# Order of ring and last-pair pieces at the end, and an earlier slot for pair 1's x, in an attention and ternary feed-forward layer

### Which function is being tuned?

```python
x = layernorm(x + attn(x))              # one head of 128, no mask in time, 4096 x 4096 scores
x = layernorm(x + ffn(x))

def ffn(x):                              # 1024 -> 4096 -> 1024
    gate = silu(bitlinear(x, w_gate))
    up = bitlinear(x, w_up)
    return bitlinear(gate * up, w_down)

def bitlinear(x, w):
    sx = 127 / clip(max|x| per row, 1e-5)
    sw = 1 / clip(mean|w|, 1e-5)
    xq = clip(round(x * sx), -128, 127) / sx
    wq = clip(round(w * sw), -1, 1) / sw
    return xq @ wq.T
```

### Which lines change?

After the loop over the pairs, the nine ring pieces of pair 14 that are left are issued one behind the other, and then pieces 8 to 21 of the last pair; before, one of each kind was issued in turn. In pair 0, the steps that make pair 1's x are moved to earlier slots: the power for the normalisation on GpSimd (ahead of the third `w_shift` of group 1), the normalisation on ScalarE (end of group 1), the maximum, the scale and the two roundings on VectorE, and the two transposes in SyncE's order.

```diff
--- before.py
+++ after.py
@@ -542,9 +542,9 @@
                     if (g, i) == (2, 3) and p + 1 < NP:
                         x_spill(p + 1, 0)
                         x_spill(p + 1, 1)
-                    if (g, i) == (3, 0) and p + 1 < NP:
+                    if (g, i) == ((3, 0) if p else (2, 4)) and p + 1 < NP:
                         turn_x(p + 1, 0)
-                    if (g, i) == (3, 3) and p + 1 < NP:
+                    if (g, i) == ((3, 3) if p else (3, 0)) and p + 1 < NP:
                         turn_x(p + 1, 1)
                     if (g, i) == ((3, 4) if p < P0 else (3, 3)) and p >= 2:
                         store(p - 2)
@@ -573,12 +573,9 @@
                     for c in PIECE_AT.get((p, g, i), ()):
                         d_piece(c)
                         n_d = c + 1
-        n_z = 8
         for c in range(n_d, 28 * (NP - 1)):
             d_piece(c)
-            d_last(n_z)
-            n_z += 1
-        for j in range(n_z, 22):
+        for j in range(8, 22):
             d_last(j)
         for c in range(28 * NP - DR, 28 * NP):
             d_piece(c)
@@ -776,7 +773,7 @@
                     g_third(((2, 1), (2, 2), (2, 3), (3, 0)).index((p, g)))
                 if g == 1 and p >= 2:
                     h_sums(p - 1)
-                if g == 2 and p + 1 < NP:
+                if g == 2 and 1 <= p and p + 1 < NP:
                     rstd(0)
                 if g == 2 and p == 1:
                     h_sums(0)
@@ -789,6 +786,8 @@
                 if g == 3 and p + 1 < NP and p + 1 >= P0:
                     x_sums(p + 1)
                 for n, k in enumerate(KG.get((p, g), ())):
+                    if (p, g, n) == (0, 1, 2):
+                        rstd(0)
                     w_shift(ND1 + 2 * k)
                     if n >= 1:
                         k_sums(k - 1)
@@ -1146,13 +1145,13 @@
             elif (g, n) == (1, 0) and q >= 0:
                 down_rest(q)
             if r < NP:
-                if (g, n) == (2, 0 if p else 1):
+                if (g, n) == (2, 0):
                     pre_max()
-                if (g, n) == (2, 2):
+                if (g, n) == (2, 2 if p else 1):
                     pre_scale(r)
-                if (g, n) == (2, 3):
+                if (g, n) == (2, 3 if p else 2):
                     pre_xf(r, 0)
-                if (g, n) == (3, 0):
+                if (g, n) == ((3, 0) if p else (2, 4)):
                     pre_xf(r, 1)
             if d >= 0 and (g, n) == ((3, 1), (2, 3), (2, 2))[min(d, 2)]:
                 down_11(d)
@@ -1461,7 +1460,7 @@
                             d_copy(p - 1, g - 2)
                         if (p, g, j) == (2, 3, 3):
                             d_copy(1, 2)
-                        if (g, j) == (2, min(p, 1)):
+                        if (g, j) == ((1, 3), (2, 1), (2, 1))[p]:
                             norm(0, xp, "xa")
                         if j == 1 and g == 3 and p >= 2:
                             norm(1, xr, "ov")
```

### What does the profiler show before the change?

One profiled execution on the slowest core, in us unless ns is written; L12 is line 12 of the kernel. 1 busy time (PEld: TensorE's weight loads), 2 busy tenths in 40 slices (PEclk: granted clock), 3 DMA queues, 4 the chain that ended last, 5 costly groups with the idle time before them and its releaser, 6 DMA issues.

```text
span 1682.8 us, 26203 instructions; the slowest of 8 cores (1649.3 to 1682.8 us)
## 1 busy us (share of the span) xinstructions
PE 1606.6 (95%) x7094; PEld 802.8 (48%) x7094; DVE 1194.3 (71%) x1831; ACT 690.4 (41%) x930; POOL 684.8 (41%) x621
## 2 busy tenths in 40 slices
PE   6999999999799999999999999999999999999986
PEld 4766566654344444444444444444444444444442
DVE  2388877756889786676776867677767768676554
ACT  1278788887731122223333232333233332323241
POOL 1255699426659643232415243232324152322310
PEclk9888988889999999999999999999999999999998
DMA  9989299966988797989898989899898979898973
GB/s 299 301 279 318 90 286 299 295 202 190 285 208 206 180 233 183 226 211 236 205 250 217 239 208 228 220 243 238 209 249 197 254 209 243 208 231 243 222 198 116
DMA packets 303068, 385.15 MB, mean 229 GB/s; under 512 B 175952, under 2 KB 200400, under 8 KB 302032
## 3 DMA queue, kind: packets, MB, share of 16 engines
q1 hardware_dynamic: 300768, 365.12, 82.9%
q0 software_dynamic: 2160, 18.35, 3.4%
HBM read 297.40 MB, written 46.14 MB: 204 GB/s over the span
## 4 chain that ended last, share of the span: by engine, by line
PE 79%; DMA 5%; DVE 5%; issue 4%; ACT 3%; SPq 2%; POOL 1%; DVEq 0%; ACTq 0%; POOLq 0%
PE ps_y L1731 20%; PE ps_a L1789 18%; PE ps_m L1758 15%; PE ps_a L1758 7%; PE ps_m L1528 4%; PE ps_y L1613 3%; PE ps_a L1647 3%; PE ps_y L1625 3%; DMA dring<-dwd 2%; PE ps_a L1747 2%; DMA xts<-xT 1%; DMA out<-xr 1%; DVE mpar L837 1%; PE ps_a L1580 1%; PE ps_y L1808 1%
## 5 line engine op out<-in xcount | busy, mean ns | idle before, releaser
L1758 PE MATMUL ps_m<-wu,xqA 128*128 128x512 fp8e4 x1360 | 345.2, 383 | 1.6 <-DVE h L1011 1.6
L1433 ACT COPY sgb<-ps_a 128x512 f32<-128x512 f32 x156 | 91.5, 586 | 472.0 <-PE ps_a L1789 471.9
L1731 PE MATMUL ps_y<-dring,hs 128*128 128x512 fp8e4 x960 | 249.1, 381 | 12.7 <-DMA dring<-dwd 12.5
L702 POOL TENSOR_TENSOR hs<-hqT 128x512 f16<-128x512 f16 x60 | 67.3, 1155 | 412.1 <-DMA hqT<-hf 379.3
L837 DVE TENSOR_REDUCE mpar<-ps_m 128x1 f32<-128x512 f32 x256 | 167.8, 685 | 89.4 <-PE ps_m L1528 86.2
L1026 DVE TENSOR_TENSOR sgb<-ps_a,sgb 128x512 f32<-128x512 f32 x156 | 107.3, 688 | 151.1 <-ACT sgb L1433 110.8
L1758 PEld LDWEIGHTS ps_m<-wu,xqA 128*128 128x128 f16 x1360 | 132.8, 99 | 165.6 <-issue 10.9
L1731 PE MATMUL ps_y<-dring,hqT 128*128 128x512 fp8e4 x716 | 184.3, 380 | 5.2 <-DVE xr L1031 5.2
L1426 ACT ACTIVATE sgb<-sgb,sgu 128x512 f32<-128x512 f32 x156 | 112.7, 723 | 165.7 <-DVE sgb L1026 165.7
L1758 PE MATMUL ps_a<-wu,xqA 128*128 128x512 fp8e4 x688 | 172.9, 380 | 1.5 <-DVE h L1011 1.5
L1016 DVE TENSOR_REDUCE hmx<-h 128x1 f32<-128x1024 f32 x128 | 156.1, 1220 | 13.2
(11 more groups left out here) (178 smaller groups left out, 2639.3 us busy)
## 6 DMA issues: line engine op xcount, KB each, us to landing
dring<-dwd SPq DMA_DIRECT2D x425, 256.0 KB, 5.5
tring<-tgd SPq DMA_DIRECT2D x52, 768.0 KB, 6.9
wst<-wdT SPq DMA_DIRECT2D x52, 512.0 KB, 6.7
wst<-wgT SPq DMA_DIRECT2D x48, 512.0 KB, 5.9
wst<-wuT SPq DMA_DIRECT2D x48, 512.0 KB, 6.0
xp<-x SPq DMA_DIRECT2D x32, 512.0 KB, 11.4
x1d<-xp SPq DMA_DIRECT2D x32, 512.0 KB, 6.1
xr<-x1d SPq DMA_DIRECT2D x30, 512.0 KB, 7.6
```

The lines of the kernel that those rows point to most:

```text
L1433: s.copy(sgb[j][:], bank).then_inc(sm["ga"], 1)
L1731: m = pe.matmul((y0, y1, y0, y1, y0, y1, y0)[i], lhs, w[:, 0 if q == 0 and z in range(12, 16) else k % 4, :], start=(k == 0 and i in (0, 1 ...
L1758: m = pe.matmul(u_bank[i % 3], xqA[p % 2][:, t, ic, :], wu8[:, ic, half(g, n)], start=(ic == 0), stop=(ic == NHC - 1))
```

### How long did it take before?

| | before |
|---|---|
| median of 3 runs | 1682.85 us |
| the profiled execution: its time, and the span of its slowest core (7) | 1684.34 us, 1682.8 us |
| spans of cores 0 to 3 / 4 to 7 | 1649.3 to 1663.2 / 1669.3 to 1682.8 us |
| granted TensorE clock, median of cores 0 to 3 / 4 to 7 | 0.988 / 0.957 |
| busy share on core 7: TensorE, VectorE, ScalarE, GpSimd | 95%, 71%, 41%, 41% |
| ring pieces `dring<-dwd` | 425 issues, 256 KB each, 5.5 us from issue to landing |

### What was predicted before the run?

The time is core 7's, whose TensorE stands still for late data at the end and at pair 1's start; 6 + 4.5 - 1 = 9.5 us gained gives 1673.3 us, between 1667 and 1680.

### What happened to the run time?

The edit saved 0.62% of the run time.

| | before | after |
|---|---|---|
| median of 6 runs each | 1682.18 us | 1670.56 us |
| ratio, 95% interval | | 0.9938 [0.9923, 0.9953] |
| spans of cores 0 to 3 | 1649.3 to 1663.2 us | 1653.5 to 1657.2 us |
| spans of cores 4 to 7 | 1669.3 to 1682.8 us | 1661.5 to 1667.9 us |
| profiled execution: its time, its slowest core | 1684.34 us, core 7 | 1669.45 us, core 4 (1667.9 us) |

What follows compares the result with a forecast made beforehand.

Steps and rivals of the forecast that it cites:

- 1 us given back: Pair 0 and its group 1: weight loads queue behind the earlier transpose and normalising enters ScalarE's work; costs 1 us.
- TensorE waits at the end for ring pieces between which the last pair's pieces travel.: After the last up block: five waits, 9.1 us, for pair 14's ring pieces, as every second piece moved is pair 15's.
- The end is worth 6 us.: After the last up block: first wait mostly stays, other four go, about 7 us; 6 us taken as other work closes up.
- No new wait when pair 15 comes to its late pieces.: Pair 15: its pieces start near 1628 us, the first is reached some 15 us later, so no new wait.
- The earlier x brings 4.5 us, less 1 us.: Start of pair 1: second transpose issued 5 us sooner, winning 4.5 of the 8.07 us wait, less 1 us of delays.
- The way to a slower time: Early transpose holds the queue 5.41 us, silu stalls, pair 15's pieces late: 13 us lost, 1686 us; slower given 0.04.

### Why the forecast of the time held and one of its two halves did not

The change does two things: it issues pair 14's last nine ring pieces ahead of the last pair's pieces, and it makes pair 1's x sooner. Forecast were 1673.3 us, that is 6 us from the end, 4.5 us from pair 1, 1 us given back. Measured were 1670.56 us and a gain of 0.62%, 10.4 us. The main cause is the order at the end and nothing else that can be measured: alone it gave a ratio of 0.9925 [0.9908, 0.9941], the earlier x alone 1.0007 [0.9997, 1.0016], both together 0.9938 [0.9923, 0.9953]. That the sum came out near is luck: one term was too small and the other was not there.

- **TensorE waits at the end for ring pieces between which the last pair's pieces travel.** Right, and shown twice. With the new order the time from issue to landing of a ring piece fell from 8.5 to 5.1 us (median, core 7) and 9.1 us of waits to none. With the old order kept and eight of the pieces between cut to 16 of 128 partitions, the kernel won 0.63% as well. The issues themselves cost at most about 1 us (19.9 against 18.9 us for the stretch). The Trainium skill, DMA: Bandwidth & Descriptors, section on queues, rings and completion order, says that each DMA engine consumes its descriptors in ring order, though a later one may finish its write before an earlier one. By that rule a piece is delayed by what is issued ahead of it, and the trace agrees for the pieces behind the first: the median landing time fell by 3.4 us when the ring pieces stood in a row. Order alone doesn't explain the first piece, which is issued 0.4 us ahead of any of the last pair's: it too landed sooner, in 4.0 in place of 6.2 us on core 7 and 4.0 in place of 5.1 us on the mean of the cores.
- **The end is worth 6 us.** Too small: 7.9 us on the mean of the cores, 7.4 to pair 15's first matmul and 0.5 behind it, and 13.2 us on core 7, the slowest (66.8 to 53.6 us from its last up block to its end). Three things were missed. Most of the first wait, 2.12 us, was kept in the forecast, as its piece is issued ahead of the last pair's; it nearly vanished (2.61 to 0.26 us on core 4, 2.12 us to none on core 7), as that piece landed sooner as well. The clock was left out: behind the longest wait, 3.40 us, the granted clock was 0.50, and pair 15's first 32 matmuls took 8.46 us in place of 7.07. And the cores differed: 22.4 to 30.8 us before, 18.9 to 19.5 after, of which the slowest core gets most.
- **No new wait when pair 15 comes to its late pieces.** Right: pieces 8 to 21 of the last pair, issued in a bunch from 1624.12 us on, were waited for by nobody.
- **The earlier x brings 4.5 us, less 1 us.** This is the step that failed. The first half was right: the second transpose was issued sooner (5.3 us on core 7, where 5 us were forecast, and 3.8 us on the mean), and pair 1 started 4.5 us sooner on the mean (69.6 to 65.1 us after pair 0). But the stretch behind it, to pair 1's fourth output projection, grew from 29.4 to 36.1 us. The forecast read the wait of 8.07 us as a hole in TensorE's work that ends when x lands, and didn't ask what else would be ready then. On core 4 VectorE rounded pair 0's activations at 448.83 us after and 448.98 us before, and on the mean of the cores only 1.1 us sooner, counted from pair 0's start: that chain, busy with the down weights, hardly started sooner, so TensorE stood still 4.3 us behind it and 3.3 us (0.8 before) for an output projection, and the clock was low behind these waits.
- **What holds the start of pair 1 is not settled, but the traces point to the stores of the down weights.** VectorE alone it isn't: with its subtractions for the down weights replaced by copies, the kernel with the early x reached the fourth projection 99.4 us after pair 0's start and the one with the late x 94.4 us. ScalarE waited 8.1 to 11.0 us with the early x and 0.9 to 5.5 us with the late one, in the same stretch, for the store of a down-weight chunk; TensorE waited for ScalarE's silu behind it. The change itself shows the same: the store that ScalarE's next chunk needs was issued 69.1 us after pair 0's start before and 69.6 us after, and landed at 79.3 and 81.5 us (means of the cores), 2.2 us later, which is what the fourth output projection lost (99.0 to 101.2 us). With the order at the end alone it landed at 79.2 us and the projection came at 98.7 us, with the earlier x alone at 80.2 and 100.3 us. With the copies it landed at 76.9 us with the late x and at 81.2 us with the early one. Cutting the next x load to an eighth, in the kernel with the copies and the early x, left ScalarE's wait at 6.7 to 9.3 us and won 2.4 us of the stretch: the load is issued behind the store waited for and ahead of the next, and only the next landed sooner. So making and storing the down weights hold this place through more than one engine, the DMA engines among them (91% busy on core 4 from 400 to 480 us before the change); that the late store is the last link is read from these traces and was not shown by a run that brings it in sooner.
- **The way to a slower time**, the early transposes holding SyncE's queue for 5.41 us and the pieces of pair 15 late, did not come: the first transpose held the queue for 1.2 to 2.7 us and the second for 1.7 to 5.7 us on the 8 cores, 5.2 us for both on the mean where they had held it for 6.3 us, and pair 15's late pieces were waited for by nobody.

### What carries over to other kernels?

Transfers needed later, woven one for one between those needed now, cost twice when the DMA engines are the limit: in the landing time of the urgent ones and, where the wait grows long, in the clock behind it. Issue the urgent ones in a row. Before counting a wait as a gain, look at what the other engines that feed the same stretch do in its shade: if their work stands at the same time in the trace whatever TensorE does, shortening the one wait only opens the next. Take out one part of a change at a time even when the sum fits, as two misses can add to a hit.

### What did the runs show of the hardware?

One wait can cost the clock of what follows. On core 7 before, the clock was 1.00 from 1600 to 1624 us, 0.91 over the stretch with the shorter waits and 0.50 in the 5 us that hold the end of the wait of 3.40 us, with matmuls of 512 columns about 0.43 us apart in place of 0.22. The Trainium skill, TensorE: Matmul & The Clock Gate, Part 1, describes a gate that halves the array's clock from 2.4 to 1.2 GHz by how busy TensorE has been; the trace agrees, with 0.50 behind the idle time and 1.00 again from 1655 us on. The price shows on all cores of the kernel before: on the three whose last wait for the ring was 2.6 to 3.4 us long, pair 15's first 32 matmuls took 8.2 to 8.4 us, counted from their start to the start of the next block; on the other five, where it was 0.7 to 1.4 us, they took 6.9 us.

What stands ahead of a transfer in SyncE's queue of issues counts more than what stands behind it, but not alone. Two stores of down weights were issued on either side of an x load of 1 MB; with the load cut to an eighth, the store behind it took 7.7 us to land in place of 10.8 us (10.2 to 10.9 us in all seven kernels with the whole load), and the one ahead of it 12.4 us in place of 11.9 us (means of 8 cores, one run each, on two chips). At the end of the kernel, though, a ring piece issued 0.4 us ahead of the first piece of the last pair took 5.1 us with those pieces behind it and 4.0 us with ring pieces behind it instead (means of 8 cores); with pieces of 32 KB behind it, it took 4.1 us.

The time that an issue holds SyncE's queue says little of its bytes: two loads of 64 KB held it for 5.82 us where two of 512 KB had held it for 4.44 us (core 2, the same place, pair 2's x), and a transpose held it for 1.2 to 11.2 us on the 8 cores of the kernel with the copies and the early x.
